# Attention inputs of a fused graph network: stacked q and k moved head by head

**Profiler page.** One profiled execution on the slowest core, in us unless ns is written; L12 is line 12 of the kernel. 1 busy time (PEld: TensorE's weight loads), 2 busy tenths in 40 slices (PEclk: granted clock), 3 DMA queues, 4 the chain that ended last, 5 costly groups with the idle time before them and its releaser, 6 DMA issues.

```text
span 508.8 us, 8330 instructions; the slowest of 8 cores (505.1 to 508.8 us)
## 1 busy us (share of the span) xinstructions
PE 452.9 (89%) x2962; PEld 356.6 (70%) x2962; DVE 361.4 (71%) x820; ACT 304.1 (60%) x621; POOL 116.9 (23%) x105
## 2 busy tenths in 40 slices
PE   7658999898899999999998799999789989999990
PEld 6645665566788876989876556666578867889880
DVE  2659878666659665677868987887665974658876
ACT  5148989775365335547565798997444423655642
POOL 1000201002455630110326500000249540001101
PEclk9959999899999999999999999999999999999996
DMA  8889889978600200005188476910700000000002
GB/s 209 266 251 250 209 215 251 234 210 245 209 0 2 62 2 0 1 2 185 26 220 225 123 219 163 260 53 1 227 2 1 1 0 1 1 0 2 0 1 82
DMA packets 31352, 56.12 MB, mean 110 GB/s; under 512 B 2176, under 2 KB 12416, under 8 KB 31232
## 3 DMA queue, kind: packets, MB, share of 16 engines
q1 hardware_dynamic: 31312, 55.60, 40.4%
HBM read 44.06 MB, written 15.73 MB: 117 GB/s over the span
## 4 chain that ended last, share of the span: by engine, by line
PE 68%; DVE 14%; ACT 5%; issue 5%; DMA 4%; SPq 1%; POOL 1%; POOLq 0%; DVEq 0%; ACTq 0%
PE bank L780 11%; PE bank L918 10%; PE bank L757 9%; PE bank L907 7%; PE bank L950 6%; PE bank L736 6%; PE bank L721 3%; PE bank L739 3%; PE bank L680 3%; PE bank L838 2%; DVE xn L1344 2%; PE bank L852 2%; DVE masked L1516 2%; PE bank L802 2%; DMA stk<-qk_parts 2%
## 5 line engine op out<-in xcount | busy, mean ns | idle before, releaser
L1516 DVE CUSTOM_DVE_ANT_0 masked<-bank,mask 128x512 f32<-128x512 f32 x128 | 85.6, 686 | 33.7 <-PE bank L907 32.0
L1170 ACT ACTIVATE probs<-masked,nmax 128x512 f32<-128x512 f32 x128 | 91.9, 719 | 29.4 <-DVE nmax L1516 29.3
L918 PE MATMUL bank<-ident,probs 128*128 128x128 f32 x512 | 79.9, 280 | 6.6 <-ACT probs L1170 2.8
L918 PEld LDWEIGHTS bank<-ident,probs 128*128 128x128 f32 x512 | 61.8, 143 | 26.1 <-issue 14.1
L907 PE MATMUL bank<-stk 128*128 128x512 f32 x128 | 62.8, 495 | 13.0 <-DMA stk<-qk_parts 7.9
L1405 DVE TENSOR_TENSOR hid_lo<-hid_z_cat,hid_hi 128x512 fp32r<-128x512 f32 x48 | 38.0, 795 | 39.3 <-ACT hid_z_cat L1080 31.0
L1162 ACT ACTIVATE pT<-bank 128x512 f32<-128x512 f32 x80 | 46.9, 586 | 8.3 <-PE bank L918 7.0
L907 PEld LDWEIGHTS bank<-stk 128*128 128x128 f32 x128 | 25.0, 197 | 35.8 <-issue 20.9
L1693 POOL TENSOR_SCALAR ve<-mv 128x4 f32<-128x4 f32 x16 | 3.9, 246 | 170.8 <-DVE mv L1331 170.5
L950 PE MATMUL bank<-pT,vn 128*32 128x256 f32 x512 | 40.4, 393 | 2.7 <-DVE ag L1556 2.7
L1072 ACT ACTIVATE hid_hi<-hid_z_cat,vectors 128x512 fp32r<-128x512 f32 x32 | 23.2, 724 | 32.3 <-PE bank L780 31.6
(11 more groups left out here) (167 smaller groups left out, 1061.8 us busy)
## 6 DMA issues: line engine op xcount, KB each, us to landing
stk<-qk_parts SPq DMA_DIRECT2D x64, 256.0 KB, 6.8
qk_parts<-pT SPq DMA_DIRECT2D x8, 512.0 KB, 8.0
qk_parts<-adjT_raw SPq DMA_DIRECT2D x8, 512.0 KB, 5.5
adjT_raw<-in_adj_turned SPq DMA_DIRECT2D x4, 1024.0 KB, 11.5
v_lo<-whole_V SPq DMA_DIRECT2D x4, 1024.0 KB, 12.2
probs<-in_adj SPq DMA_DIRECT2D x2, 1024.0 KB, 12.6
pT<-in_adj SPq DMA_DIRECT2D x2, 1024.0 KB, 12.5
res<-in_x SPq DMA_DIRECT2D x4, 512.0 KB, 9.6
```

The source lines that it names most:

```text
L918: last = pe.transpose(bank[:, k * P:(k + 1) * P], PR[:, t % PROBS, k * P:(k + 1) * P], ident[:, :])
L1170: act.activation(PR[:, i % PROBS, :], SM[:, i % MASKED, :], ACT.Exp, scale=-1.0, bias=NMAX[:, i % MASKED:i % MASKED + 1], accum_out=RS[:, ...
L1516: dve.tensor_tensor_reduce(SM[:, i % MASKED, :], banks[4 + i % SCORE_BANKS][:, :], MASK[s][:, b, :], -float(HD) ** -0.5, 3.0e38, ALU.add, ...
```

**Old kernel.**

| | us |
|---|---|
| three runs, median (lowest to highest) | 516.12 (513.25 to 516.63) |
| the profiled execution, its own time | 510.7 |
| its span, slowest core (all: 505.1 to 508.8) | 508.8 |
| PE busy / DVE busy / ACT busy in it | 452.9 / 361.4 / 304.1 |

**Reference program.**

```python
q = split_heads(x @ Wq + bq)
k = split_heads(x @ Wk + bk)
v = split_heads(x @ Wv + bv)
scores = jnp.einsum('bhqd,bhkd->bhqk', q, k) / np.float32(np.sqrt(HD))
scores = jnp.where(adj[:, None, :, :] > 0, scores, NEG)
attn = jax.nn.softmax(scores, axis=-1)
out = jnp.einsum('bhqk,bhkd->bhqd', attn, v)      # then @ Wo + bo
x = _layernorm(x + out)                            # layers 1 to 3 follow
```

**Patch.** The stack of a (slot, group) moves by head: for each head, q's high and low part each go to every second of 128 partitions, for two contraction rows (a broadcast read), and k's two parts in turn go to all 128; 12 moves in place of 8. The scratch tensors are laid out by head to match, and the contraction rows are interleaved in place of being in blocks of 32. TensorE waits for head j ahead of the j-th tile of a segment, not for everything ahead of the first. `spill` stores high and low parts by a store each, the high one without waiting for the low. `all_rows` is loaded in two: the rows of bv where it was, the rest after the stacks. The values of slot 1 of the first pair are made at tiles 0 and 1 of the stream, as they were for the second pair. VectorE takes degree and mask of slot 0 ahead of the low parts of slot 1; those of slot 1 come one or two tiles later.

```diff
         wq_loaded, wk_loaded, wv_loaded = (once(f"{n}_loaded") for n in ("wq", "wk", "wv"))
         columns_loaded, rows_loaded = once("columns_loaded"), once("rows_loaded")
+        bv_loaded = once("bv_loaded")
         wo_loaded = once("wo_loaded")
         wq_lo = once("wq_lo_made")
         qkv_hi, qkv_lo = once("wq_wk_wv_hi_made"), once("wk_wv_lo_made")
...
         v1T_in_psum = signal("v1T_in_psum", range(NB))
         v1T_kept = signal("v1T_kept", range(NB))
         gram_kept = signal("gram_kept", range(7))
-        spilled = [signal(f"spilled{w}", [(s, 1) for s in SLOTS], 16, ahead=[(s, 0) for s in SLOTS]) for w in range(2)]
-        stacked = [[signal(f"stacked{s}{w}", [(1, r) for r in range(4)], 16, ahead=[(0, r) for r in range(4)])
-                    for w in range(2)] for s in SLOTS]
+        spilled = [signal(f"spilled{w}", [(s, 1, a) for s in SLOTS for a in range(2)], 16,
+                          ahead=[(s, 0, a) for s in SLOTS for a in range(2)]) for w in range(2)]
+        stacked = [[signal(f"stacked{s}{j}", [(1, r) for r in range(3)], 16, ahead=[(0, r) for r in range(3)])
+                    for j in range(GH)] for s in SLOTS]
         stored = [signal(f"stored{s}", ["out"], 16) for s in SLOTS]
...
         out_v = out.rearrange("g (t p) d -> g p t d", p=P)
-        scratch = [[nc.dram_tensor(f"qk_parts{s}{w}", (2, P, N), F32).ap() for w in range(2)] for s in SLOTS]
+        scratch = [[nc.dram_tensor(f"qk_parts{s}{w}", (GH, HD, 2, N), F32).ap() for w in range(2)] for s in SLOTS]
         whole = {name: nc.dram_tensor(f"whole_{name}", w.shape, F32).ap()
...
                 def spill(it, s, g):
+                    if not (g == 0 and it == 0):
+                        for j in range(GH):
+                            sp.wait_ge(*stacked[s][j].at(it, (1 - g, 2), g))
                     for w in range(2):
-
-                        if not (g == 0 and it == 0):
-                            sp.wait_ge(*stacked[s][w].at(it, (1 - g, 3), g))
-                        sp.wait_ge(*dve_lo.at(it, (s, g, w)))
-                        sp.dma_start(scratch[s][w].rearrange("a p n -> p a n"),
-                                     STG[g][w].bitcast(F32)).then_inc(*spilled[w].step((s, g)))
+                        for a in range(2):
+                            sp.wait_ge(*(dve_lo if a else act_hi).at(it, (s, g, w)))
+                            sp.dma_start(scratch[s][w][:, :, a, :].rearrange("j p n -> (j p) n"),
+                                         STG[g][w][:, a, :].bitcast(F32)).then_inc(*spilled[w].step((s, g, a)))
                 def stack(it, s, g):
...
                     elif it > 0:
                         sp.wait_ge(*pe_z.at(it, (s, 1)))
                     for w in range(2):
-                        sp.wait_ge(*spilled[w].at(it, (s, g)))
-                        for r in range(4):
-                            part = r % 2 if w == 0 else r // 2
-                            sp.dma_start(STK[s][r * HD:(r + 1) * HD, w, :, :].bitcast(F32),
-                                         scratch[s][w][part].rearrange("(j p) n -> p j n", p=HD)
-                                         ).then_inc(*stacked[s][w].step((g, r)))
+                        sp.wait_ge(*spilled[w].at(it, (s, g, 1)))
+                    for j in range(GH):
+
+                        for a in range(2):
+                            q = scratch[s][0][j, :, a, :].rearrange("p (o n) -> p o n", o=1).to_broadcast([HD, 2, N])
+                            sp.dma_start(STK[s][a::2, 0, j, :].bitcast(F32), q).then_inc(*stacked[s][j].step((g, a)))
+
+                        k = scratch[s][1][j].rearrange("p (a o) n -> (p a) o n", o=1).to_broadcast([2 * HD, 2, N])
+                        sp.dma_start(STK[s][:, 1, j, :].bitcast(F32), k).then_inc(*stacked[s][j].step((g, 2)))
                 def load_to_split(name, dst):
...
                         sp.wait_ge(*act_adjT.at(it, (0, NB - 1)))
                     else:
                         for w in range(2):
-                            sp.wait_ge(*spilled[w].at(it, (1, 1)))
+                            sp.wait_ge(*spilled[w].at(it, (1, 1, 1)))
                     sp.dma_start(ADJT_RAW[:, :, :], adjT_v[2 * it - 2 + s]).then_inc(*adjT_loaded.step(s))
                 sp.dma_start(W_QKV[0], chunked(Wq)).then_inc(wq_loaded, 16)
...
                 sp.dma_start(XT_RAW[0][1], xT_v[1]).then_inc(*xT_loaded[1].step("x"))
                 sp.dma_start(W_QKV[2], chunked(Wv)).then_inc(wv_loaded, 16)
                 sp.dma_start(ADJ[0], adj_v[0]).then_inc(*adj_loaded[0].step("adj"))
-                sp.dma_start(all_rows[:, :], rows_to_all(rows)).then_inc(rows_loaded, 16)
+                sp.dma_start(bv_rows, rows_to_all(rows[0:D])).then_inc(bv_loaded, 16)
                 spill(0, 0, 0)
                 stack(0, 0, 0)
                 sp.dma_start(ADJ[1], adj_v[1]).then_inc(*adj_loaded[1].step("adj"))
                 spill(0, 1, 0)
                 stack(0, 1, 0)
+                sp.dma_start(all_rows[:, D:N_ROWS], rows_to_all(rows[D:N_ROWS])).then_inc(rows_loaded, 16)
                 for s in SLOTS:
                     sp.dma_start(RES[s][:, :, :], x_v[s]).then_inc(*x_loaded[s].step("x"))
                 sp.dma_start(wo[:, :, :], chunked(Wo)).then_inc(wo_loaded, 16)
...
                     pe.transpose(OUT_T[:, 0:P], ident[:, :], ident[:, :])
                 first_qk(0, 0)
                 first_qk(0, 1)
-                for s in SLOTS:
-                    for half in range(2):
-                        project_v(0, s, s, half)
+                for half in range(2):
+                    project_v(0, 0, 0, half)
                 for it in range(1, PAIRS + 1):
...
                         if i < TILES:
                             s, g, b, j = tile_of(i)
-                            if i % SEG_TILES == 0:
-                                for w in range(2):
-                                    pe.wait_ge(*stacked[s][w].at(it, (g, 3), 1 - g))
+                            if i % SEG_TILES < GH:
+                                pe.wait_ge(*stacked[s][j].at(it, (g, 2), 1 - g))
                             if i < SCORE_BANKS:
                                 if it > 1:
...
                                 pe.wait_ge(*dve_max.at(it, i - SCORE_BANKS))
                             pe.matmul(banks[4 + i % SCORE_BANKS][:, :], STK[s][:, 0, j, b * P:(b + 1) * P],
                                       STK[s][:, 1, j, :], start=True, stop=True).then_inc(*pe_scores.step(i))
-                        if i < 2 and it > 1:
+                        if i < 2:
                             project_v(it, it, 1, i)
                         t = i - LAG
                         if 0 <= t < TILES:
...
                     if s:
-                        act.wait_ge(*spilled[w].at(it, (0, g)))
+                        act.wait_ge(*spilled[w].at(it, (0, g, 1)))
                     act.wait_ge(*pe_qk.at(it, (s, g, w)))
                     act.activation(STG[g][w][:, 0, :], work_bank(("qk", s, g, w))[:, :], ACT.Identity,
                                    bias=bqk[:, w, g:g + 1]).then_inc(*act_hi.step((s, g, w)))
...
                     lo_part(0, 0, 0, w)
                 keep_xT(0, 1)
                 split_qkv(2)
+                degree_in(0, 0)
+                make_mask(0, 0)
                 for w in range(2):
                     lo_part(0, 1, 0, w)
-                degree_in(0, 0)
-                make_mask(0, 0)
-                dve.wait_ge(rows_loaded, 16)
-                for s in SLOTS:
-                    for half in range(2):
-                        values(s, s, half)
+                dve.wait_ge(bv_loaded, 16)
+                for half in range(2):
+                    values(0, 0, half)
                 for it in range(1, PAIRS + 1):
...
                             dve.tensor_tensor_reduce(
                                 SM[:, i % MASKED, :], banks[4 + i % SCORE_BANKS][:, :], MASK[s][:, b, :], -float(HD) ** -0.5,
                                 3.0e38, ALU.add, ALU.min, NMAX[:, i % MASKED:i % MASKED + 1]).then_inc(*dve_max.step(i))
-                        if 0 <= i - 1 < 2 and it > 1:
+                        if 0 <= i - 1 < 2:
                             values(it, 1, i - 1)
                         if it > 1:
                             finish_before(it - 1, i)
```

More of the change, by code:

```diff
@@ L73 @@
 WO_AT = {55: (0, 0), 61: (0, 1)}
-DEGREE_AT, MASK_AT = 5, 8
+DEGREE_AT, MASK_AT = 7, 9
 def tile_of(i):
@@ L463, in build @@
         work += work_xnT(0) + work_p1(0) + work_qk(0) + work_xnT(1) + work_p1(1)
-        work += work_qk(1) + [(("v at start", s, h), dve_v, (s, h), -s) for s in SLOTS for h in range(2)]
+        work += work_qk(1) + [(("v at start", 0, h), dve_v, (0, h)) for h in range(2)]
         while len(work) % 4:
@@ L477, in v_key @@
         def v_key(turn, s, half):
-            return ("v in stream" if s and turn > 1 else "v at start", s, half)
+            return ("v in stream" if s else "v at start", s, half)
```

(6 more changed lines are left out.)

**Estimate beforehand.** The core's one DMA queue was taken to bound the kernel where the change acts; start gains don't add up, leaving 2.4 to 4.5 us after 93 us, so 516.1 becomes 512.0 us, 8 in 10 between 507.5 and 516.0.

**Outcome.** The kernel now needs 1.2% more time.

| | before | changed |
|---|---|---|
| median us (lowest to highest) | 516.12 (513.25 to 538.85) | 520.63 (519.47 to 546.72) |
| ratio to before | | 1.0123, 95% interval 1.0089 to 1.0158 |
| the profiled execution: own time / span | 510.7 / 508.8 | 519.47 / 517.6 |

The ratio leaves out one run on each side in which the cores of one die ran at a lower clock. The kernel is slower, by 1.2%; 512.0 us was forecast.

A forecast was written before the change was run, and what follows sets the result against it.

The forecast's parts named there:

- the DMA queue bounds the first 93 us: From the start to the last segment's first score at 93.31 us, the core's one DMA queue was taken to set the time.
- gains of compute are lost there: What PE won at the start it would wait for at the last segment's stack, all but three tiles' worth.
- the 1.93 us of "issue" before the last segment: Ahead of the last segment's first score at 93.31 us, 1.93 us of "issue" was read as waiting for its stack's moves.
- only the order within the 2 MB changes: At each stack, the change was taken to move the same 2 MB, now by head.
- only a segment's fourth tile has the old condition: In a segment, only the fourth tile would still need the whole stack; three tiles would run earlier.
- the same bytes by then: By the last segment's stack, the queue would have carried the same bytes as in the kernel before.
- Three tiles earlier, 2.4 us at each of two places: At the first stack and the last segment, three tiles of 0.8 us run earlier: 2.4 us gained at each.
- a start 3.3 us better: At the start, the gains less the 1.24 us of value work were put at about 3.3 us net.
- 384 KB less ahead of the first stack, 1.6 us: Ahead of the first stack, 384 KB of rows leave the queue: 1.6 us gained.
- 1.24 us of value work into the stream: At the start, half of 2.48 us of value work moves from idle VectorE into the stream: 1.24 us lost.
- The rival, stacks made 20% slower by the smaller moves or the spread rows: Each stack some 20% slower, 2 us lost at each place, value work not hidden: about 519 us; over 1% slower 0.07.
- The second pair's stacks off the path: In the second pair, the stacks were taken not to affect the kernel's time; no size given.

**Why the kernel got slower where faster was forecast.**

The main cause is that the change merged two waits of SyncE into one, and its description does not say so. A stack goes through DRAM: q and k are spilled and then read back in another order, and a read may only be issued when its spill has landed. The kernel before issued q's four moves as soon as q's spill had landed, while k's spill was still in the queue. The changed kernel moves by head, each head needs both q and k, and so it waits for both spills ahead of its first move. With k's spill landed and nothing behind it the queue runs dry: 12 GB/s over 18 to 20 us of the changed kernel, against 175 GB/s before. The first pair has four stacks; in the 2 us ahead of each the queue moved 80 to 162 GB/s, and 257 to 381 before (means of 8 cores). The queue sets the time there, so the last stack of the first pair began at 89.7 us and not at 78.4, and the pair's last score at 120.6 us and not at 113.1.

Two runs show it from both sides. That wait alone, put into the kernel before by one line, made it slower by 0.83% (0.41 to 1.25); the changed kernel with q's moves let out after q's spill was within noise of the kernel before (1.0013, 0.9994 to 1.0032), where the changed kernel was at 1.0123. Neither is the whole proof alone: the first made 3.6 of the 7.5 us at the pair's last score, and the second also sends k's moves after all of q's in place of head by head.

The number of moves is an aggravation and not the cause. SyncE took 0.585 us (median) to issue a move of 128 KB of the changed kernel: at most 131,072 B / 0.585 us = 224 GB/s while such moves go out alone, and for a whole stack, 2 MB issued in 8.2 us, 256 GB/s. With other transfers still queued this is hidden: 16 moves a stack in the kernel before, 8.0 us of issue in place of 4.1, cost nothing (0.9954). Behind an empty queue it seems not to be: the wait alone puts the last stack at 81.8 us, the rest of the change with its twelve moves but without that wait at 81.8 too, both together at 89.7, and with 16 moves a stack in place of the twelve at 92.9, with a ratio of 1.0268. On this the Trainium skill's page "DMA: Bandwidth & Descriptors", section "Issuing engines are not separate DMA queues", says that the time a sequencer needs to initiate a DMA is usually small relative to the DMA itself. For one move this trace agrees, 0.585 us of issue beside 3.6 us (median) from issue to landing; but at the 245 GB/s that the kernel before moved over 10 to 100 us such a move is only 0.53 us of the queue, so a row of them is not hidden.

Point by point:

- That the DMA queue bounds the first 93 us and that gains of compute are lost there: held, and it is why the loss reached the end. The last stack's first issue moved by 11.3 us; TensorE's waits for stacks rose from 6.4 to 12.2 us (means of 8 cores). So did the reading of the 1.93 us of "issue" before the last segment as a wait for its stack: the last of these moves landed at 93.2 us, and the score ran at 93.31.
- That only the order within the 2 MB changes and the stacks otherwise start as before: this is the step that failed. That only a segment's fourth tile has the old condition read the wait on TensorE's side alone; on SyncE's side the condition of the first move got stricter, from q's spill to both. The diff showed it. By 100 us of the slowest core 19.29 MB had moved since 10 us, and 22.07 MB before, so "the same bytes by then" was wrong by 2.8 MB.
- Three tiles earlier, 2.4 us at each of two places: the mechanism is there. In the slowest core the first three scores ran at 24.8, 27.0 and 28.8 us in place of 30.7 and after; the fourth, at 32.29 us, was no earlier. In the mean of 8 cores the second segment began 1.5 us earlier (50.9 for 52.4), where a start 3.3 us better was forecast in all, and by the last segment that was lost. There the start by head is worth more: in the changed kernel with q's moves let out early and in the kernel before with the wait for both, the last stack began at the same 81.8 us and had landed at 95.9 and 95.3 us, but its first score ran at 91.8 and 95.3, and the pair's last at 113.2 and 116.7. That fits a gain of some 3.5 us, though these two kernels differ in more than that.
- 384 KB less ahead of the first stack, 1.6 us: with only the second half of the change (the rows loaded in two, the values of slot 1 in the stream, VectorE's new order) the stacks do start 1.1 to 2.1 us earlier, but its time is 1.0015 (0.9993 to 1.0036): no gain.
- 1.24 us of value work into the stream: in the changed kernel it cost nothing that shows. It ran at 28.2 and 29.9 us, in the waits for the third and the fourth head. Without the start by head it does cost: with the second half of the change alone the fourth score came 2.1 us later, though the first came 2.1 us earlier. This is where that half's earlier stacks went.
- The rival, stacks made 20% slower by the smaller moves or the spread rows, had the right sign; its 2 us at each of two places was far under the 11 us by which the last stack was late, and its cause was not the leading one: from a stack's first issue to its last landing it took 13.6 us for 13.1 (means of 8 cores and four stacks), 4% and not 20%.
- The second pair's stacks off the path: held. The changed kernel was 7.5 us late at the first pair's last score and 7.6 us at the end.

What stays open: how the loss divides between the wait and the twelve moves, as each was tried only with or without the other and not in steps. And eight moves a stack with the rows apart, the wait for both and no start by head came out at 1.0192 (1.0114 to 1.0269), more than the wait alone at 1.0083 (1.0041 to 1.0125). It differs in the spread rows, the four spills and the value work; which of these adds to it was not isolated. The traces point to the value work: the second stack landed at 48.9 and 49.4 us in the two, but the fourth score ran at 37.6 and 33.6 us, and the second segment began at 55.9 and 52.8 (means of 8 cores).

**What to carry to other kernels.**

When data goes out to DRAM and comes back, the first read's wait is a hole in the queue unless something else is queued behind the write; before merging or reordering such waits, ask what the queue carries in the meantime. Finer moves for an earlier start are worth it only if the parts that can go early still go early: split by the consumer's need (heads) and by the producer's order (q, then k) at once, and check that bytes per move over its issue time stays above the queue's rate.

**What the runs showed of the hardware.**

- In these kernels the issue time of a move on SyncE's queue goes with its form and not with its bytes: median 0.43 us for 32 neighbouring partitions with four rows of 2 KB (256 KB), the same 0.43 us with two rows (128 KB); 0.585 to 0.60 us with a broadcast source, both for 64 partitions, every second one (128 KB), and for all 128 (256 KB); 0.605 us for 32 partitions, every fourth one (256 KB).
- A queue that ran dry did not come back at once: in the changed kernel a stack issued from 18.51 us on moved next to nothing by 20 us (12 GB/s) and 175 GB/s over the two microseconds after. Around the start of its first, second and fourth stack no data packet moved for 1.5 to 1.8 us (means of 8 cores; 0.2 to 0.6 in the kernel before). At the third, where a copy of weights was queued behind the spill, it was 0.7 us. SyncE took less than 0.1 us of it, from the spill's landing to the first issue; at those three stacks the first packet started 1.3 us after that issue began, 0.7 us after it ended. "DMA: Bandwidth & Descriptors" of the Trainium skill, section "Latency and other measured facts", gives about 600 ns to the first byte on this path; counted from the end of the issue, this trace is near it. The smallest time from issue to landing of the changed kernel's q moves was 2.3 us.
- Doubling the moves of a stack, at 0.43 us each, cost nothing as long as the queue had other work (0.9954, 0.9910 to 0.9999).
- The granted clock was low around and after the changed kernel's last wait. In its slowest core TensorE was busy for 0.93 us of 98 to 100 us and not at all over 102 to 104; the granted clock was 0.50 (1.2 GHz) from 101 to 110 us, until 6 us after the end of the wait, and 1.00 again over 112 to 114.
